# Four pieces and shared copies at the two ends of a 64-step convolution pipeline, with loads and statistics in another order

**Trace summary.** The page is one execution under the profiler, slowest core; times in us unless marked ns, Lnnn a source line. Parts: engine busy times, 40 slices in busy tenths (PEclk is TensorE's granted clock), DMA queues, the critical chain, the costliest instruction groups (busy, mean ns, idle before and its releaser), DMA issues.

```text
span 753.6 us, 14104 instructions
## 1 busy us (share of the span) xinstructions
PE 645.9 (86%) x5714; PEld 265.8 (35%) x5714; DVE 688.8 (91%) x555; ACT 576.1 (76%) x700; POOL 572.2 (76%) x420
## 2 busy tenths in 40 slices
PE   0779999988998988889988889888889888898994
PEld 0233333333433333333333333333333333333331
DVE  6579999999998999998998999989999989899865
ACT  6658888877797887788877788877778878779630
POOL 6767887888878898778788777788777779777510
PEclk9989999999999999999999999999999999999898
DMA  9966999999999999999999999999999999999559
GB/s 367 424 244 252 407 427 417 426 427 429 431 429 429 428 429 428 431 429 430 426 431 426 419 427 420 429 421 423 427 427 420 420 423 418 420 416 418 216 237 360
DMA packets 26736, 303.50 MB, mean 403 GB/s; under 512 B 6512, under 2 KB 9904, under 8 KB 10800
## 3 DMA queue, kind: packets, MB, share of 16 engines
q1 hardware_dynamic: 26528, 302.48, 95.6%
q10 hardware_dynamic: 144, 0.13, 0.1%
HBM read 151.60 MB, written 150.99 MB: 402 GB/s over the span
## 4 chain that ended last, share of the span: by engine, by line
DVE 48%; PE 22%; issue 13%; DMA 10%; POOL 3%; ACT 3%; SPq 0%; DVEq 0%; POOLq 0%; ACTq 0%
DVE x_sb L458 25%; DVE strip_max L419 20%; PE ab_ps L524 8%; PE c_ps L565 6%; DMA x_sb<-x_in 6%; PE ab_ps L542 5%; DMA x_out<-x_sb 4%; ACT f_sb L358 2%; POOL sums L270 2%; PE c_ps L591 1%; PE ab_ps L553 1%; DVE tapw L451 1%; DVE stats L411 1%; PE ab_ps L521 1%; DVE pooled L435 1%
## 5 line engine op out<-in xcount | busy, mean ns | idle before, releaser
L458 DVE SCALAR_TENSOR_TENSOR x_sb<-c_ps,zbias,x_sb 128x1536 f32<-128x1536 f32 x190 | 343.0, 1805 | 18.2 <-PE c_ps L565 17.0
L419 DVE TENSOR_REDUCE strip_max<-x_sb 128x3 f32<-128x1536 f32 x192 | 333.2, 1738 | 0.2 <-DMA x_sb<-x_in 0.2
L270 POOL TENSOR_TENSOR sums<-sums,x_sb 128x1152 f32<-128x1152 f32 x120 | 318.0, 2650 | 7.1
L336 ACT ACTIVATE squares<-x_sb,ref 128x2304 bf16<-128x2304 f32 x128 | 282.4, 2207 | 10.1 <-DMA x_sb<-x_in 9.7
L270 POOL TENSOR_TENSOR sums<-x_sb 128x1152 f32<-128x1152 f32 x60 | 159.1, 2652 | 98.5 <-DMA x_sb<-x_in 89.7
L565 PE MATMUL c_ps<-fields,tapw 32*128 32x384 f32 x1520 | 187.5, 546 | 11.2 <-DVE x_sb L458 10.7
L524 PE MATMUL ab_ps<-x_sb,w_fold 128*32 128x480 f32 (+2 forms) x1536 | 174.3, 583 | 2.2 <-ACT fields L370 0.5
L542 PE MATMUL ab_ps<-f_sb,stw 128*32 128x392 f32 x1152 | 143.3, 508 | 14.4 <-ACT f_sb L358 14.4
L553 PE MATMUL ab_ps<-s_sb,const_sb 32*128 32x384 f32 x1152 | 135.7, 482 | 0.6 <-ACT s_sb L365 0.6
L358 ACT ACTIVATE f_sb<-ab_ps,fbias 128x480 f32<-128x480 f32 (+1 forms) x192 | 118.1, 633 | 19.8 <-PE ab_ps L524 15.5
L349 ACT ACTIVATE sums<-sums 128x1152 f32<-128x1152 f32 x60 | 69.6, 1160 | 70.0 <-POOL sums L270 70.0
(11 more groups left out here) (49 smaller groups left out, 224.3 us busy)
## 6 DMA issues: line engine op xcount, KB each, us to landing
x_sb<-x_in SPq DMA_DIRECT2D x62, 2304.0 KB, 16.7
x_out<-x_sb SPq DMA_DIRECT2D x62, 2304.0 KB, 16.0
x_sb<-x_in SPq DMA_DIRECT2D x6, 768.0 KB, 8.5
x_out<-x_sb SPq DMA_DIRECT2D x6, 768.0 KB, 5.1
const_sb<-const_in SPq DMA_DIRECT2D x1, 352.5 KB, 10.5
const_sb<-const_in ACTq DMA_DIRECT2D x1, 128.0 KB, 5.1
w_sb<-w_in SPq DMA_DIRECT2D x1, 64.0 KB, 10.6
vec_sb<-vec_in SPq DMA_DIRECT2D x1, 2.5 KB, 10.8
```

The source lines that it names most:

```text
L270: nc.gpsimd.tensor_tensor(to, quarter(h, 0) if j == 1 else to, quarter(h, j), ALU.add).then_inc(summed, 1)
L336: nc.scalar.activation(squares[:], half(h)[:, j * QPIX:(j + 1) * QPIX], ACT.Square, bias=ref[:, m:m + 1], scale=-1.0, accum_out=stats_of(m ...
L419: nc.vector.tensor_reduce(strip_max[:, p, :], blocks, AX.XY, ALU.max).then_inc(maxed, 1)
L458: nc.vector.scalar_tensor_tensor(part, c_banks(h, g)[:, :, 0:GPIX], zbias[:], part, ALU.add, ALU.add).then_inc(c_added, 1)
```

**Timings so far.**

| what | before |
|---|---|
| median of 3 runs | 751.42 us (750.68 to 753.61) |
| the profiled execution, its span | 755.62 us, 753.6 us |
| busy: TensorE, VectorE, ScalarE, GpSimd | 86%, 91%, 76%, 76% |
| moved, mean rate | 303.5 MB, 403 GB/s |
| DMA share, 200 to 300 us and 300 to 400 us | 1.01, at 429 GB/s |
| DMA share, 38 to 57 us and 57 to 76 us | 0.66, 0.64 |
| DMA share, 697 to 716 us and 716 to 735 us | 0.51, 0.60 |
| first stores begin to be issued at | 58.54 us |
| the VectorE operation fbias, in step 3 and in step 59 | 77.63 us, 699.69 us |
| share of the chain that ended last: VectorE, TensorE, DMA | 48%, 22%, 10% |

**Computes.**

```python
# x: (32, 128, 96, 96) float32; Cm = 32; K = 3
xn = group_norm(x, groups=32)                     # mean and variance of 4 channels of an image
f = relu(conv1x1(xn, w1, b1))                     # 128 -> 32 channels
pooled = xn.reshape(N, C, 3, 32, 3, 32).max(axis=(3, 5))
g = relu(conv1x1(pooled, w1, b1))                 # 3x3 gates for each image and channel
W_dyn = wk * g + bk                               # every (image, channel) has its 3x3 kernels
y = grouped 3x3 convolution of f with W_dyn, padding 1, + b_adap
out = x + conv1x1(y, w_fuse, b_fuse)              # 32 -> 128 channels
```

**Patch.** The first two and last four halves are projected and spread in four pieces of three rows and not three of four. In the last three halves VectorE makes the second of three f tiles and copies pieces 2 and 3 of the fields. The last four halves are stored in groups and not the last two. Loads 8 and 9 are issued right after stores 0 and 1. In steps 0 and 1 VectorE's work and the statistics of image 1 take another order, rouse (matmuls whose results are overwritten) has two tiles and is run twice, and in every even step ScalarE's total moves behind take_st.

```diff
--- before.py
+++ after.py
@@ -29,13 +29,22 @@
 NA = len(AUNITS)
-PIECES = 3
-PROWS = CROWS // PIECES
-SW = PROWS * FW
-TPIX = PROWS * WID
+FIRST, LAST, SHARED = 2, 60, 61
+def pieces(t):
+    return 4 if t < FIRST or t >= LAST else 3
+def piece_rows(t):
+    return CROWS // pieces(t)
 GROUPS = 3
+GROUPED = 4
 GPIX = CPIX // GROUPS
@@ -73,7 +82,7 @@
         x_sb = sb("x_sb", [P, NX, PIX])
         f_sb = sb("f_sb", [P, FROWS, FW])
-        s_sb = sb("s_sb", [P, PROWS, FW])
+        s_sb = sb("s_sb", [P, 4, FW])
         fields = [sb(f"fields{i}", [P, CPIX]) for i in range(2)]
         squares = sb("squares", [P, QPIX], bf16)
         sums = [sb(f"sums{i}", [P, 2 * SUMPIX]) for i in range(2)]
@@ -152,6 +161,8 @@
         st_summed = sem("st_summed")
         st_ready = sem("st_ready")
         b_summed = sem("b_summed")
+        f_by_dve = sem("f_by_dve")
+        fields_by_dve = sem("fields_by_dve")
         fields_ready = sem("fields_ready")
         c_summed = sem("c_summed")
         c_added = sem("c_added")
@@ -197,7 +208,13 @@
         def stored(h):
-            return 16 * (h // SLOTS + (GROUPS if h >= STEPS - HALVES else 1))
+            return 16 * (h // SLOTS + (GROUPS if h >= STEPS - GROUPED else 1))
+        def fields_of(t):
+            return fields[t % 2][:].rearrange("p (c w) -> p c w", c=pieces(t))
+        def f_by_act(t):
+            return NA * (t + 1) - max(t + 1 - SHARED, 0)
         block = ctx.enter_context(nc.Block())
@@ -230,11 +247,15 @@
                 load(h)
             with nc.allow_non_contiguous_dma(reason="the first pixel of each image"):
                 sp.dma_start(pixels[:], x_d.rearrange("n p w -> p n w")[:, :, 0]).then_inc(pixels_loaded, 16)
-            for h in range(STEPS - HALVES):
+            for h in range(STEPS - GROUPED):
                 store(h)
-                if 1 <= h and h - 1 + SLOTS < STEPS:
+                if h < HALVES:
+                    load(h + SLOTS)
+                elif HALVES < h and h - 1 + SLOTS < STEPS:
                     load(h - 1 + SLOTS)
-            for h in range(STEPS - HALVES, STEPS):
+            for h in range(STEPS - GROUPED, STEPS):
                 for g in range(GROUPS):
                     store_group(h, g)
             for h in range(STEPS - SLOTS, STEPS):
@@ -353,6 +374,8 @@
             def take_f(t):
                 act.wait_ge(fbias_ready, t // HALVES + 1)
                 for u in range(NA):
+                    if t >= SHARED and u == 1:
+                        continue
                     r, rows = AUNITS[u]
                     act.wait_ge(a_summed, NA * t + u + 1)
                     nc.scalar.activation(f_sb[:, r:r + rows, 1:1 + WID],
@@ -361,14 +384,16 @@
             def take_st(t):
                 act.wait_ge(st_summed, t + 1)
-                rows = slice(0, 32 * PIECES)
-                nc.scalar.activation(s_sb[rows], ab_ps[rows, 3, 0:SW].rearrange("p (r w) -> p r w", w=FW),
+                rows, r = slice(0, 32 * pieces(t)), piece_rows(t)
+                nc.scalar.activation(s_sb[rows, 0:r, :],
+                                     ab_ps[rows, 3, 0:r * FW].rearrange("p (r w) -> p r w", w=FW),
                                      ACT.Copy).then_inc(st_ready, 1)
             def take_fields(t):
                 act.wait_ge(b_summed, t + 1)
-                nc.scalar.activation(fields[t % 2][:].rearrange("p (c w) -> p c w", c=PIECES),
-                                     ab_ps[:, 0:PIECES, 0:TPIX], ACT.Copy).then_inc(fields_ready, 1)
+                c = 2 if t >= SHARED else pieces(t)
+                nc.scalar.activation(fields_of(t)[:, 0:c, :], ab_ps[:, 0:c, 0:piece_rows(t) * WID], ACT.Copy
+                                     ).then_inc(fields_ready, 1)
             act.wait_ge(stats_zeroed, 1)
             for h in range(HALVES):
@@ -379,12 +404,15 @@
             square(2, 1)
             act.wait_ge(f_zeroed, 1)
             for t in range(STEPS):
-                if HALVES <= t and t + AHEAD - 1 < STEPS:
+                ahead = HALVES <= t and t + AHEAD - 1 < STEPS
+                if ahead and t % HALVES == 1:
                     total(t + AHEAD - 1)
                 take_f(t)
                 if t + AHEAD < STEPS:
                     square(t + AHEAD, 0)
                 take_st(t)
+                if ahead and t % HALVES == 0:
+                    total(t + AHEAD - 1)
                 if t + AHEAD < STEPS:
                     square(t + AHEAD, 1)
                 take_fields(t)
@@ -450,8 +478,21 @@
                 dve.wait_ge(tapw_summed, n + 1)
                 nc.vector.tensor_copy(tapw[:], tapw_ps).then_inc(tapw_ready, 1)
+            def share_f(t):
+                r, rows = AUNITS[1]
+                dve.wait_ge(a_summed, NA * t + 2)
+                dve.wait_ge(fbias_ready, t // HALVES + 1)
+                nc.vector.tensor_scalar(f_sb[:, r:r + rows, 1:1 + WID],
+                                        ab_ps[:, 1, 0:rows * WID].rearrange("p (r w) -> p r w", w=WID),
+                                        fbias[:], 0.0, ALU.add, ALU.max).then_inc(f_by_dve, 1)
+            def share_fields(t):
+                dve.wait_ge(b_summed, t + 1)
+                nc.vector.tensor_copy(fields_of(t)[:, 2:pieces(t), :],
+                                      ab_ps[:, 2:pieces(t), 0:piece_rows(t) * WID]).then_inc(fields_by_dve, 1)
             def product(h, g):
-                wait(dve, c_summed, GROUPS * h + g + 1)
+                dve.wait_ge(c_summed, GROUPS * h + g + 1)
             def add(h, g):
                 part = group(h, g)
@@ -474,19 +515,33 @@
             strip_maximum(2, 2)
             for t in range(STEPS + 1):
                 n, k = t // HALVES, t % HALVES
-                ahead, c = t + AHEAD < STEPS, t >= 1
+                ahead = t + AHEAD < STEPS
+                if t == 0:
+                    for j in range(3):
+                        strip_maximum(3, j)
+                    take_ref(2)
+                    take_tapw(0)
+                    second_total(0)
+                    second_total(1)
+                    pool_maxima(1)
+                    continue
+                shared = SHARED <= t < STEPS
+                if shared:
+                    share_f(t)
                 product(t - 1, 0)
-                if k == 1 and n + 1 < N:
+                if k == 1 and 1 < n + 1 < N:
                     take_stats(n + 1)
-                if c:
-                    add(t - 1, 0)
+                add(t - 1, 0)
                 if ahead:
                     strip_maximum(t + AHEAD, 0)
                 product(t - 1, 1)
-                if c:
-                    add(t - 1, 1)
+                if t == 1:
+                    take_stats(1)
+                add(t - 1, 1)
                 if ahead:
                     strip_maximum(t + AHEAD, 1)
+                if shared:
+                    share_fields(t)
                 product(t - 1, 2)
                 if k == 1 and n + 1 < N:
                     take_gates(n + 1)
@@ -494,13 +549,9 @@
                     take_ref(n + 2)
                 if k == 0 and n < N:
                     take_tapw(n)
-                if c:
-                    add(t - 1, 2)
+                add(t - 1, 2)
                 if ahead:
                     strip_maximum(t + AHEAD, 2)
-                if t == 0:
-                    second_total(0)
-                    second_total(1)
                 if ahead and (t + AHEAD) % HALVES == 1:
                     pool_maxima((t + AHEAD) // HALVES)
@@ -511,6 +562,7 @@
                 r, rows = AUNITS[u]
                 if u == 0:
                     wait(pe, fields_ready, t)
+                    wait(pe, fields_by_dve, t - SHARED)
                     pe.wait_ge(fold_ready, n + 1)
                 for q in range(CHUNKS):
                     first = HROWS * k + CROWS * q + r - 1
@@ -526,32 +578,34 @@
                 last.then_inc(a_summed, 1)
-            def rouse():
-                for u in range(1):
+            def rouse(times):
+                for u in [0, 1] * times:
                     for q in range(CHUNKS):
                         last = nc.tensor.matmul(ab_ps[q * CM:(q + 1) * CM, u, 0:5 * WID], w1_sb[:, 0:CM],
                                                 x_sb[:, 0, 0:5 * WID], start=True, stop=True)
                 last.then_inc(roused, 1)
-                pe.wait_ge(roused, 1)
             def project(t):
-                pe.wait_ge(f_ready, NA * (t + 1))
+                pe.wait_ge(f_ready, f_by_act(t))
+                wait(pe, f_by_dve, t + 1 - SHARED)
+                r = piece_rows(t)
                 for kh in range(3):
-                    for c in range(PIECES):
-                        at = PROWS * c + kh
-                        last = nc.tensor.matmul(ab_ps[32 * c:32 * c + 32, 3, 0:SW].rearrange(
+                    for c in range(pieces(t)):
+                        at = r * c + kh
```

(21 more changed lines are left out.)

**Forecast.** DMA engines were taken to bound the middle and TensorE the last four halves. 751.4 less 9 us at the start and 6.5 at the end gave 736, taken as 737 us, range 731 to 744.

**Outcome.** The kernel needs nearly the same time, 0.32% less.

| what | before | after |
|---|---|---|
| median, 20 executions each | 751.39 us (749.82 to 755.86) | 749.36 us (747.30 to 751.20) |
| ratio after to before | | 0.9968, 95% interval 0.9957 to 0.9980 |
| the profiled execution, its span | 755.62, 753.6 us | 747.33, 745.5 us |
| DMA share 38 to 57 us, 57 to 76 us | 0.66, 0.64 | 0.97, 0.75 |
| loads 8, 9, 10 and 11 issued at | 69.4, 80.2, 90.5, 101.3 us | 58.8, 74.1, 89.3, 95.7 us |

The change wins 0.3% (some 2.4 us, by the ratio), where 14 were forecast.

What follows compares the result with a forecast made beforehand.

Steps and rivals of the forecast that it cites:

- 9 us at the start: Start, 50 to 78 us: of some 13 us idle DMA time about 4 stay, so 9 us are won.
- 6.5 at the end: Last four halves: 4 us from project and spread, 1.5 from shared fields, about 1 from the drain.
- what the start wins reaches the end: Middle, 200 to 680 us: DMA engines set the pace at 11.1 us a half; idle start time returns in full.
- TensorE's 4.07 us wait: Start: moving the statistics removes this wait and the half-speed clock of 46 to 50 us; first add at 44.
- only about 4 us of DMA time stay idle: Start: load 8 follows its store at once, leaving about 4 of some 13 us idle.
- the case for slower: Early transfers only queue; VectorE's copies and the later total delay every image's gates: 755 us; chance of slower 0.02.
- 1.05 us a half: Last four halves: project and spread fall from 2.18 and 2.13 us to about 1.65 each, 4 us in all.
- half a microsecond with each shared copy: After spread: sharing fields halves the 1.13 us the next half's first product waits on, three times: 1.5 us.
- the f shares: Last halves: VectorE's shares of f were to hide behind a product.
- in the drain, as forecast at about 1 us: After the last add: storing halves 60 and 61 in groups saves about 1 of 6 us.

**Why the prediction was wrong.**

The forecast was 737 us, 14 us under the median before; measured were 2.4 us less (ratio 0.9968). The main cause: the gain was forecast as 9 us at the start and 6.5 at the end. Measured, the new start without the early loads wins 5.7 us (ratio 0.9924), the new end 1.4, and two parts of the change that were taken as helpful or harmless cost some 2.7 us (loads 8 and 9 issued early) and 2.2 us (ScalarE's total later in even steps). These four are differences between neighbours in one row of kernels, so that they add up to the measured -2.2 us is no check of its own.

1. *The middle is bound by the DMA engines, so what the start wins reaches the end.* Right. In all traces of this study loads follow each other at 11.20 to 11.21 us from load 11 to the last (4.72 MB in that time, 421 GB/s), whatever lead the start gave, and the lead over before at load 11 was still there at the last load within 0.8 us.

2. *The start wins 9 us: TensorE's 4.07 us wait goes, and with it the half-speed clock, and the first half's third add ends near 54 us.* Mis-sized. The add ended at 50.6 us, sooner than forecast (58.5 before). But the 9 us held the early loads as a help; with them the new start is worth about 3 us (5.7 - 2.7), without them 5.7. And the start was read from a single execution: conv_a and project of step 0 took 4.39 and 4.09 us there, since TensorE was still at half speed (1.2 GHz), while the same instructions took 3.43 and 2.18 in another execution of the same start, which was 3.1 us ahead at load 11. Against the one trace the new start without the early loads is 7.8 us ahead at load 11 (93.5 against 101.3 us), against the other 4.7, and 5.7 lies between. The times of before fall into two groups that lie as far apart as the two traces, with 16 of 26 executions in the faster one (749.6 to 751.7 us; the profiled one took 755.6), so most likely the start that was to be beaten was often the faster one. The wait itself didn't go: in three of the eight traces with the new start TensorE waits 2.05 us at that place, and a half-speed stretch follows from 42 to 46 us (46 to 50 before); in the other five it waits 1.4 us and runs at full speed from 42 to 46 us. That cost little: with total alone put back the stretch is missing and load 11 goes out 0.6 us earlier. The Trainium skill (TensorE: Matmul & The Clock Gate, What's actually happening) says that the number of slow matmuls at the start varies from run to run of one kernel; the two traces of this start agree, with the durations above.

3. *Load 8 follows its store at once, so only about 4 us of DMA time stay idle.* This step failed. A load waits until the store of its slot has landed, and what stands behind it in the queue waits too. Load 8 went out 8.2 us behind its store. Load 9, issued earlier, waited 13 us for store 1, which shared the DMA engines with load 8, and held back store 2 by 2.7 us (74.5 against 71.8) and load 10 by 6.9 (89.3 against 82.5). From 50 to 78 us some 6 us of DMA time stayed idle (a DMA share of 0.79; before 0.52). With the old load order the share is no lower (0.80) and 322 GB/s are moved instead of 294, so the early loads didn't help, as the step had it, but hurt. With the old order put back alone the kernel took 746.4 us and not 749.4, and with total in its old place too 744.45 and not 746.9: the early loads cost 2.4 to 3.0 us. Load 11 went out at 95.7 us with the early loads and at 93.5 without, and the middle kept that.

4. *The later place of ScalarE's total costs at most a fraction of a microsecond, which stood only in the case for slower.* Mis-sized: with total alone in its old place the kernel took 746.9 us and not 749.4, and with the load order put back too 744.45 and not 746.4, so it costs 2.0 to 2.5 us. How is open. The middle has the same spacing of loads, and the last load goes out only 0.5 to 0.7 us later. What goes with the later place is a longer wait of TensorE for the gates' weights (2.06 to 2.11 us and not 1.83 to 1.87, medians of the waits of 1.4 us or more) and a lower mean granted clock over all executions: 0.9615, 0.962, 0.963 and 0.965 in the four kernels with this new place, 0.964 with total still later, behind the copy of the fields, and 0.966 to 0.967 in those with the old one. That either costs the 2 us isn't shown. Moving total behind the copy of the fields brought 746.4 to 745.3 us, within the noise of both answers. Letting VectorE's share of f start one step later, which takes a 1.34 us wait of TensorE out of step 61, brought 746.4 to 744.5 us with total left in its new place.

5. *In the last four halves TensorE is the limit, 1.05 us a half fall away, and half a microsecond with each shared copy; the f shares hide behind a product.* This step failed, and it is the largest error: 6.5 us were forecast and 1.4 measured. Project and spread did fall from 2.18 and 2.13 to 1.69 and 1.63 us. But each product of a group waits for the add of the group before (both need the same banks of c_ps) and each add for its product: a product of 0.93 us and an add of 1.82, with their hand-over, make 2.87 us a group, and 8.6 us for three groups with the taps on top. Before, the step was at 9.1 to 9.2 us, so there were 0.2 to 0.5 us to win and not 1.5. After, two steps took 9.06 and 8.76 us. 0.6 us goes again in step 61, where VectorE's share of f doesn't hide but keeps TensorE waiting 1.34 us: from the gates of step 59 to those of step 61 it took 21.0 us, and 20.4 with that share left out of step 61. In sum the steps win nothing: with the new start and the old load order and total, it took 61.3 us from the last load to the end of the last add with the old end and 61.4 with the new. What the end does win is in the drain, as forecast at about 1 us: the end of the span comes 5.3 us behind the last add and not 6.9. Most likely that is the storing of halves 60 and 61 in groups, as more is moved earlier (288 and not 204 GB/s from 710 to 726 us); it was not timed apart. The two kernels took 745.82 and 744.45 us, six executions each with overlapping intervals, so 1.4 us rests on these times and the two traces together; put alone on the kernel before the new end won 0.1% (ratio 0.9987, interval 0.9967 to 1.0008).

**What to carry to other kernels.**

Before a term is taken off the busiest engine, look at what hands buffers round beside it: here a product and an add alternate on the same PSUM banks, and shortening the engine's other work turned into waits of 0.3 to 0.5 us. In an in-order queue a transfer issued earlier isn't free: ask what stands behind it while it waits, and follow the order for three or four more entries. Where parts of a change can help or hurt by 2 to 3 us each, time them apart; here the change without two of its parts is at 744.45 us, 7.2 us by the ratio (0.9904) under the kernel before. And before a wait or a clock at the start is priced from one trace, look whether the times of the kernel fall into groups.

**What the runs showed of the hardware that had not been expected.**

TensorE's granted clock differed between executions with the same instructions, at places where it changes the time. The start of before took 3.1 us more or less to load 11 in two traces. Behind a wait of 1.34 us in step 61, 24 matmuls took 1.69 us in four traces and 2.78 and 2.93 in two. In the middle, which is bound by DMA, 15 or more stretches of 4 us with a lowered clock in each trace left the spacing of loads at 11.2 us. Behind the last load, where the transfers no longer set the pace, the distance to the end was 69.4 and 69.9 us in the two traces of the new end whose clock fell between 690 and 716 us, and 66.1 to 66.7 in the other four. With the old end it was 70.0 us in the one trace with such a fall (the kernel before, from 697 to 704 us) and 68.0 and 68.2 in the other two, so most of the 3.3 us between the traces of before and after at that place is the clock and not the change.
